# Attention with the feed-forward part one tile later, the context product turned, and a reordered state-space lead-in

**Profiler page.** One profiled execution on the slowest core, in us unless ns is written; L12 is line 12 of the kernel. 1 busy time (PEld: TensorE's weight loads), 2 busy tenths in 40 slices (PEclk: granted clock), 3 DMA queues, 4 the chain that ended last, 5 costly groups with the idle time before them and its releaser, 6 DMA issues. The chain is left out here.

```text
span 1689.7 us, 21662 instructions
## 1 busy us (share of the span) xinstructions
PE 1533.2 (91%) x8448; PEld 1172.6 (69%) x8448; DVE 712.2 (42%) x1454; ACT 383.4 (23%) x784; POOL 284.8 (17%) x400
## 2 busy tenths in 40 slices
PE   7888888987658888999999989999999999999999
PEld 3666666655447667787877767676778778787866
DVE  0233333331249797677677663273121212121213
ACT  1111111110255453443434312100111111111110
POOL 1000000000015433424142240123000000000003
PEclk9899999997768889999999989999999999999999
DMA  9422222600300000212212322585486868676644
GB/s 367 171 96 100 99 99 99 249 1 0 125 1 1 7 1 25 77 38 63 75 44 66 105 79 81 205 310 202 165 292 216 301 216 291 226 267 249 245 163 151
DMA packets 129689, 235.37 MB, mean 139 GB/s; under 512 B 8155, under 2 KB 40923, under 8 KB 125014
## 3 DMA queue, kind: packets, MB, share of 16 engines
q1 hardware_dynamic: 121654, 213.95, 35.7%
q0 software_dynamic: 4864, 15.21, 2.6%
q10 hardware_dynamic: 3104, 5.31, 0.8%
HBM read 217.08 MB, written 18.94 MB: 140 GB/s over the span
## 5 line engine op out<-in xcount | busy, mean ns | idle before, releaser
L1968 PEld LDWEIGHTS psC<-C_hTs,C_w 128*128 128x128 f32 x1536 | 209.3, 190 | 6.7 <-issue 6.7
L1968 PE MATMUL psC<-C_hTs,C_w 128*128 128x160 f32 x1536 | 212.1, 300 | 0.0
L2174 DVE TENSOR_TENSOR C_hTs<-C_sl,psC 128x160 f32<-128x160 f32 x128 | 41.1, 321 | 208.8 <-ACT C_sl L2044 208.8
L1061 PE MATMUL psB<-B_xmT,w_in_a 128*128 128x128 f32 x768 | 111.7, 283 | 11.1 <-ACT B_xmT L1307 11.1
L1976 PE MATMUL psC<-C_w,C_hTs 128*128 128x512 f32 x256 | 114.1, 598 | 0.9 <-DVE C_hTs L2174 0.8
L1061 PEld LDWEIGHTS psB<-B_xmT,w_in_a 128*128 128x128 f32 x768 | 100.2, 199 | 13.6 <-ACT B_xmT L1307 13.3
L2044 ACT ACTIVATE C_sl<-psC 128x160 f32<-128x160 f32 x128 | 38.8, 303 | 266.2 <-PE psC L1968 194.0
L1897 POOL DMA_INDIRECT C_gathered<-expert_rows,C_slot_i x16 | 16.7, 1044 | 477.7 <-DMA expert_rows<-C_gathered 473.1
L1976 PEld LDWEIGHTS psC<-C_w,C_hTs 128*128 128x128 f32 x256 | 47.3, 190 | 55.6 <-issue 54.6
L1199 PE MATMUL psB<-B_w2r,B_hT 128*128 128x512 f32 x128 | 77.8, 740 | 5.4 <-DVE B_hT L1642 4.5
L1006 POOL TENSOR_TENSOR B_vend<-B_v,ones 128x128 f32<-128x128 f32 x64 | 59.5, 930 | 117.6 <-DVE B_v L1578 117.6
(11 more groups left out here) (290 smaller groups left out, 2612.8 us busy)
## 6 DMA issues: line engine op xcount, KB each, us to landing
C_w<-in_ew SPq DMA_DIRECT2D x48, 1024.0 KB, 9.5
C_w<-in_ew SPq DMA_DIRECT2D x16, 2048.0 KB, 11.0
A_ctx_dk<-in_ctxT SPq DMA_DIRECT2D x16, 1024.0 KB, 6.7
A_ctx_kd<-in_ctx SPq DMA_DIRECT2D x16, 1024.0 KB, 6.8
B_w13r<-in_sw SPq DMA_DIRECT2D x64, 256.0 KB, 3.2
w_in_a<-in_ew SPq DMA_DIRECT2D x16, 1024.0 KB, 7.2
B_w2r<-in_sw SPq DMA_DIRECT2D x32, 256.0 KB, 3.7
C_w<-in_sw SPq DMA_DIRECT2D x8, 1024.0 KB, 16.1
```

The costliest lines, as they stand in the source:

```text
L1061: mm = nc.tensor.matmul(ps[:, B_XZ[j], a * P:(a + 1) * P], w_in[k][:, m * P:(m + 1) * P], xmT[:, k, :], start=(k == 0), stop=(k == KD - 1))
L1968: mm = nc.tensor.matmul(ps[:, 2 + m % 3, a * CAP:(a + 1) * CAP], w_of(q, a, k, m), xsT[q][:, k, :], start=(k == 0), stop=(k == KD - 1))
L2174: nc.vector.tensor_tensor(eT[q][:, m, :], sl[m % 2][:, 0:CAP], ps[:, 2 + m % 3, CAP:2 * CAP], ALU.mult).then_inc(s_e, 1)
```

**Old kernel.**

| what | value |
|---|---|
| median of three runs | 1691.39 us (1691.02 to 1692.36) |
| the profiled execution's own time, and its span | 1691.39 us, 1689.7 us |
| TensorE busy, over the span | 1533.2 us (91%) |
| TensorE busy in 100 to 140 us / 180 to 220 us (attention, steady) | 36.75 / 36.47 of 40 us, granted clock 1.00 |
| TensorE busy in 380 to 420 us (last tile of attention) | 31.65 of 40 us, granted clock 0.69 |
| TensorE busy in 420 to 460 / 460 to 500 us (lead-in) | 22.58 / 23.77 of 40 us, granted clock 0.74 / 0.70 |
| VectorE busy in 420 to 460 / 500 to 550 us | 11.39 of 40 / 47.58 of 50 us |

**Computes.**

```python
def attention_part(x, context, ...):                 # E = 512, one head, 512 context rows per sequence
    z = self_attn(x, Wq1, Wk1, Wv1)                  # causal, with a length from energy[:, 0] != 0
    x = layer_norm(x + z, ln1_g, ln1_b)
    energy = einsum('bqd,bkd->bqk', x @ Wq2, context @ Wk2)
    lengths = sum(energy[:, 0] != 0, axis=-1)
    score = softmax(where(kidx >= lengths, -inf, energy) / sqrt(32), axis=-1)
    z = einsum('bqk,bkd->bqd', score, context @ Wv2)
    x = layer_norm(x + z, ln2_g, ln2_b)
    z = relu(x @ fc1_w + fc1_b) @ fc2_w + fc2_b
    return layer_norm(x + z, ln3_g, ln3_b)

def state_space_part(x, ...):                        # 1024 inner channels
    xe, z = split(x @ W_in, 2)
    xc = silu(conv_b + causal convolution of xe with 4 taps)
    dt_raw, Bm, Cm = split(xc @ W_xproj)
    dt = softplus(dt_raw @ W_dt + b_dt)
    y = scan(xc, dt, exp(A * dt_cum), Bm, Cm) + xc * D_skip
    y = y * silu(z)
    y = (y - mean) * rsqrt(var + eps) * ln_g + ln_b
    return y @ W_out

# third part: shared feed-forward and 16 routed experts (two per row); the change leaves it alone
```

**Patch.** In attention the feed-forward part of tile t - 1 runs in step t, with banks (`B_F`, `B_Y`) and a copy of x2 (`x2b`, with the bias already added by GpSimd) of its own. The context product is turned: the probabilities are stationary and 512 columns of the context move, in eight matmuls. Its rows are copied out by ScalarE, transposed by TensorE and copied again. The values and the attend product of tile t + 1 now stand ahead of the cross values of tile t. VectorE does the first norm of tile t + 1 before the second norm of tile t. The loops over pairs of tiles are written out. In the lead-in of the state-space part the projections of tile 0 go to four banks, the silu of tile 0 no longer stands behind the offset product, and the offset product and the scaling of the weights come after the projections of tile 1. VectorE waits for the channel constants only ahead of the convolution.

```diff
@@ -130,8 +130,9 @@
 
         ps = ctx.enter_context(nc.psum_tensor("psA", [P, 8, 512], F32))
 
-        B_TR, B_V, B_E, B_LEN = 0, 1, 2, 3
-        B_E2, B_C, B_Z, B_LEN2 = 4, 5, 6, 7
+        B_TR, B_V, B_E = 0, 1, 2
...
@@ -169,9 +170,11 @@
         pr2T = sb("pr2T", [P, KS, P])
         cT = pr2T
         x2 = sb("x2", [P, D])
+        x2b = sb("x2b", [P, D])
+        c_row = pr2
         uT = sb("uT", [P, KD, P])
         hT = uT
-        x3 = msk2
+        x3 = x2b
 
         bst = [sb(f"bst{n}", [P, 6]) for n in range(4)]
         mv = [sb(f"mv{n}", [P, 2]) for n in range(4)]
...
@@ -303,26 +307,36 @@
                 rsqrt(1, 0)
                 rsqrt(0, 1)
 
+            def biased(t):
+                pool.wait_ge(s_x2, t + 1)
+                if t > 0:
+
+                    pool.wait_ge(s_done, t)
+                nc.gpsimd.tensor_tensor(x2b[:], x2[:], fc2_b[:], ALU.add).then_inc(s_x2b, 1)
+
+            def prologue():
+                rsqrt(0, 0)
+                rsqrt(1, 0)
+                rsqrt(0, 1)
+                pool.wait_ge(s_w["rest"], 16 * 5)
+
             def step(t, q, more):
-                rsqrt(2, t)
+                if t >= 2:
+                    rsqrt(3, t - 2)
+                if t >= 1:
+                    biased(t - 1)
                 if more:
                     rsqrt(1, t + 1)
+                rsqrt(2, t)
+                if t + 2 < NT:
                     rsqrt(0, t + 2)
-                rsqrt(3, t)
-
-            def last(t, q, more):
-
-                rsqrt(2, t)
-                if more:
-                    rsqrt(1, t + 1)
-                rsqrt(3, t)
-
-            prologue()
-            with nc.gpsimd.Fori(0, NT // 2 - 1) as g:
-                step(2 * g, 0, True)
-                step(2 * g + 1, 1, True)
-            last(NT - 2, 0, True)
-            last(NT - 1, 1, False)
+
+            def last():
+                rsqrt(3, NT - 2)
+                biased(NT - 1)
+                rsqrt(3, NT - 1)
+
+            steps(prologue, step, last)
 
         @block.tensor
         def _(pe):
...
@@ -410,17 +425,19 @@
                     mm = nc.tensor.transpose(ps[:, B_E2, b * P:(b + 1) * P], pr2[:, b * P:(b + 1) * P], c["ident"][:])
                 mm.then_inc(s_pT_mm[1], 1)
 
-            def contexts(t, q, h):
-                if h == 0:
-                    pe.wait_ge(s_pT[1], t + 1)
-                    pe.wait_ge(s_kd[q], 16 * (t - q) + 32)
-                for m in range(KD):
-                    for b in range(KS):
-                        o = m * P + h * L
-                        mm = nc.tensor.matmul(ps[:, B_C, o:o + L], ctx_kd[q][:, h, b, m * P:(m + 1) * P],
-                                              pr2T[:, b, h * L:(h + 1) * L], start=(b == 0), stop=(b == KS - 1))
-                if h == 1:
+            def contexts(t, q, bs):
+                pe.wait_ge(s_pT[1], t + 1)
+                pe.wait_ge(s_kd[q], 16 * (t - q) + 32)
+                for b in bs:
+                    for h in range(2):
+                        mm = nc.tensor.matmul(ps[h * L:(h + 1) * L, B_C, :], pr2T[:, b, h * L:(h + 1) * L],
+                                              ctx_kd[q][:, h, b, :], start=(b == 0), stop=(b == KS - 1))
+                if KS - 1 in bs:
                     mm.then_inc(s_c_mm, 1)
+
+            def contexts_transposed(t):
+                pe.wait_ge(s_crow, t + 1)
+                transposes(B_C, c_row, s_cT_mm)
 
             def cross_values(t):
                 pe.wait_ge(s_c, t + 1)
@@ -430,18 +447,24 @@
 
             def x2_transposed(t):
                 pe.wait_ge(s_x2, t + 1)
-                transposes(B_C, x2, s_tr2)
+                if t > 0:
+
+                    pe.wait_ge(s_h, 4 * t)
+                transposes(B_F, x2, s_tr2)
 
             def hidden(t):
                 pe.wait_ge(s_uT, t + 1)
-                widths_out(B_C, fc1, uT, s_f1_mm)
-
-            def feed_forward(t):
+                widths_out(B_F, fc1, uT, s_f1_mm)
+
+            def feed_forward(t, ks):
                 pe.wait_ge(s_h, 4 * t + 4)
-                for k in range(KD):
-                    nc.tensor.matmul(ps[:, B_Z, :], hT[:, k, :], fc2[:, k, :], start=(k == 0), stop=False)
-                nc.tensor.matmul(ps[:, B_Z, :], c["ones"][0:1, :], fc2_b[0:1, :], start=False,
-                                 stop=True).then_inc(s_z3, 1)
+                if t > 0:
+
+                    pe.wait_ge(s_ownx, 2 * t - 1)
+                for k in ks:
+                    mm = nc.tensor.matmul(ps[:, B_Y, :], hT[:, k, :], fc2[:, k, :], start=(k == 0), stop=(k == KD - 1))
+                if KD - 1 in ks:
+                    mm.then_inc(s_z3, 1)
 
             def prologue():
 
...
@@ -465,33 +488,45 @@
 
             def step(t, q, more):
                 cross_energies(t, q)
+                if t > 0:
+                    x2_transposed(t - 1)
                 if more:
                     xn_transposed(t + 1)
-                keys_that_count(1, B_LEN2, t)
+                keys_that_count(1, t)
                 if more:
                     queries(t + 1)
                 cross_probabilities_transposed(t)
                 if more:
                     energies(t + 1)
-                contexts(t, q, 0)
+                contexts(t, q, (0, 1))
                 if more:
-                    keys_that_count(0, B_LEN, t + 1)
-                contexts(t, q, 1)
+                    keys_that_count(0, t + 1)
+                contexts(t, q, (2, 3))
+                if t > 0:
+                    hidden(t - 1)
+                contexts_transposed(t)
                 if more:
                     probabilities_transposed(t + 1)
+                    values(t + 1)
+                    attend(t + 1)
                 cross_values(t)
-                if more:
-                    values(t + 1)
-                x2_transposed(t)
-                if more:
-                    attend(t + 1)
-                hidden(t)
+                if t > 0:
+                    feed_forward(t - 1, (0,))
                 if more:
                     x1_transposed(t + 1, 1 - q)
+                if t > 0:
+                    feed_forward(t - 1, (1,))
+                if more:
                     cross_queries(t + 1)
-                feed_forward(t)
-
-            steps(nc.tensor, prologue, step)
+                if t > 0:
+                    feed_forward(t - 1, (2, 3))
+
+            def last():
+                x2_transposed(NT - 1)
+                hidden(NT - 1)
+                feed_forward(NT - 1, range(KD))
+
+            steps(prologue, step, last)
 
...
@@ -518,10 +553,14 @@
                 act.wait_ge(s_pT_mm[0], t + 1)
                 nc.scalar.copy(pr1T[:], ps[:, B_E, 0:P]).then_inc(s_pT[0], 1)
 
+            def context_rows(t):
+                act.wait_ge(s_c_mm, t + 1)
+                nc.scalar.copy(c_row[:], ps[:, B_C, :]).then_inc(s_crow, 1)
+
             def relu(t):
                 act.wait_ge(s_f1_mm, t + 1)
                 for m in range(KD):
-                    nc.scalar.activation(hT[:, m, :], ps[:, B_C, m * P:(m + 1) * P], ACT.Relu,
+                    nc.scalar.activation(hT[:, m, :], ps[:, B_F, m * P:(m + 1) * P], ACT.Relu,
                                          bias=fc1_b[:, m:m + 1]).then_inc(s_h, 1)
 
             def prologue():
@@ -538,26 +577,32 @@
                 act.wait_ge(s_w["rest"], 16 * 5)
 
             def step(t, q, more):
+                if t > 0:
+                    copy_of(s_tr2, t, uT, B_F, s_uT)
                 if more:
                     copy_of(s_tr, 2 * t + 3, tT, B_TR, s_tT)
                 softmax(1, t)
                 if more:
                     copy_of(s_q_mm, 2 * t + 3, q1T, B_TR, s_q)
                 copy_of(s_pT_mm[1], t + 1, pr2T, B_E2, s_pT[1])
+                context_rows(t)
                 if more:
                     softmax(0, t + 1)
-                copy_of(s_c_mm, t + 1, cT, B_C, s_c)
+                if t > 0:
+                    relu(t - 1)
+                copy_of(s_cT_mm, t + 1, cT, B_C, s_c)
                 if more:
                     probabilities(t + 1)
-                copy_of(s_tr2, t + 1, uT, B_C, s_uT)
-                relu(t)
-                if more:
                     copy_of(s_tr, 2 * t + 4, tT, B_TR, s_tT)
                     copy_of(s_q_mm, 2 * t + 4, q2T[1 - q], B_TR, s_q)
 
-            steps(nc.scalar, prologue, step)
-
-        OWN_F, OWN_B = 5, 7
+            def last():
+                copy_of(s_tr2, NT, uT, B_F, s_uT)
+                relu(NT - 1)
+
+            steps(prologue, step, last)
+
+        OWN_F, OWN_B, OWN_X = 5, 5, 2
 
         @block.vector
         def _(dve):
...
@@ -651,6 +696,10 @@
                 nc.vector.reciprocal(rinv[1][:], rsum[1][:]).then_inc(s_ownb, 1)
                 dve.wait_ge(s_ownb, OWN_B * t + 4)
                 dve.wait_ge(s_z2, t + 1)
+                if t > 0:
+
+                    dve.wait_ge(s_tr2, t)
+                    dve.wait_ge(s_x2b, t)
```

(180 more changed lines are left out.)

8 lines of the change are left out of this document (4 added, 4 removed).

**Outcome.** Run time went down by 5.6%.

The changed kernel took 1597.24 us (median of four runs, 1594.65 to 1600.26); beside it the kernel before took 1691.2 us. The ratio is 0.9444, with an interval from 0.9422 to 0.9466. The prediction was 1641 us with a range from 1630 to 1656 us: the side was right, the gain of 94 us is nearly twice the 50 us that were forecast, and the time is outside the range.

The account below looks back on a forecast made before the run. The prediction took TensorE to bound attention, in eight steps of 40 us, about 36 us of each busy. Work 34 us, order 4 us and lead-in 12 us summed to 50 us, so 1641 us, range 1630 to 1656 us.

Parts of the forecast that it names:

- TensorE sets the time of attention: Attention stage: TensorE is the bound, in eight steps of 40 us each, of which it is busy about 36 us.
- Work: Attention, first term: turned context product with four more transposes, and no bias matmul, take 4.3 us off each step, 34 us in eight.
- Order: Attention, second term: tile 6's feed-forward part moves into the last step, where TensorE idles; the first has none; 4 us more.
- Lead-in: State-space lead-in, third term: tile 0's silu follows its convolution at once, the projection waits one more block; 12 us earlier.
- The strongest case for slower: Attention steps bound by waits through masks and softmax, lead-in gain handed back to VectorE: about 1697 us; chance of slower 0.02.

**Why the forecast fell short of the gain.**

The main cause of the measured outcome, a gain of 94 us (1691 to 1597 us): TensorE sets the time of attention, and the change takes both its work and its waits there. From one step to the next it took 44.0 us, now 35.8 us; of these 8.2 us, 5.4 us are busy time and 2.8 us idle time. Attention as a whole, with its start, gave 71 us by the two traces and the lead-in 23 us. With single parts put back, the kernel lost 20.3 us with the old lead-in and 26.3 us with the old context product. What is left, 47 us if these two add up, goes to the new order in attention together with what comes with it: the bias that left TensorE, the first step without a feed-forward part, and the written-out loops.

Point by point:

- **TensorE sets the time of attention.** Right. The forecast gave a step 40 us; it was 44 us, with 39.5 us of them busy. A stretch of 240 us with six cross energies in it had been read as six steps, and it held five and a half.
- **Work: 34 us for the turned product and the bias, 4.3 us a step.** The sizes of the products held. The turned product took 3.87 us (forecast 3.65 us) in place of 7.45 us, its transposes 0.6 us. Put back alone, the old form cost 2.7 us in each full step and 9.7 us in the last one, 26.3 us in all by the times; with about 1.1 us a step for the bias, 35 us. That this comes so near to 34 us is in part luck: a full step gave less for the product than the forecast's 3.2 us, and the last one three times as much, because the clock was slow there. And it is worth this only in the new order. In the old order the turned product, put in alone, gave 10.5 us, and none of it in the seven steps before the last, which took 306.5 us with it and 306.6 us without it.
- **Order: 4 us. This is the step that failed.** The forecast counted the feed-forward part that moves from the first step into the last, where TensorE idles, and let the waits come out even: some of 0.5 to 0.7 us gone, one of 0.7 us new. That move came about as said: the first step got 10.6 us shorter, the next six 8.2 us each, and with the context product in its old form the last one took 53.3 us with a feed-forward part more, against 52.8 us before. What failed is the 4 us for the whole order. If the turned product (26.3 us), the lead-in (20.3 us) and the bias (about 9 us, an estimate from 1.1 us a step) are taken from the 94 us, some 38 us are left for it and the loops. With the product turned and the old lead-in in both kernels, the step from the old order to the new one, with the bias and the loops, was worth 64 us (1681.4 to 1617.5 us). In six steps the waits came to 27.2 us before and to 10.5 us after. The largest, 1.5 to 2.1 us a step for the cross mask, had been on the list of TensorE's waits and was not followed back. It hung on VectorE: in one step the cross energies ended at 153.5 us, but VectorE was in the third norm of the tile whose second feed-forward product had just ended, and began to count the keys at 155.48 us. With that norm taken one tile later, and two sets of transposes over the count of the keys, the wait is gone, and 0.56 us of wait for another copy stand in its place. With the deferred feed-forward part and the context product in its old form, idle time was already down from 4.5 to 1.74 us a step, as in the changed kernel: the order did it, not the turned product.
- **The clock was left out.** In the kernel before, the granted clock over steps 0 to 6 was 0.98, and the queries behind the mask's wait ran slow in three of the six steps (5.45 us instead of 3.8 us; the clock's two levels are 1.2 and 2.4 GHz). In the new order it was 1.00. In the kernel with only the product turned it was 0.95: the work that was saved came back as slow products and 1.1 us of new wait. The Trainium skill, "TensorE: Matmul & The Clock Gate", Part 1, says that TensorE's default state is the throttled one, and that activity releases it. The trace agrees in the direction: with the values moved away from before the norm, 1.10 us of attend product became 1.92 us behind a wait of 4.2 us.
- **Last step.** The forecast had nothing there beyond the 4.3 us of each step. It gave 9.2 us, since the old context product ran at the slow clock in it, 13.9 us for 64 records, and the turned one needs 5.7 us. In the old order, too, most of the turned product's gain was here, 7.6 of 10.5 us.
- **Lead-in: 12 us.** Right in the mechanism, short in size: it gave 20.3 us by the times and 22.7 us by the traces. The silu of tile 0 came 17.2 us earlier after the end of attention. The projection behind it and the time steps then ran at the full clock (1.91 and 2.05 us in place of 3.70 and 3.75 us), so VectorE began with the softplus of tile 0 18.6 us earlier. In ScalarE's list the copy of tile 1's input no longer stood behind the softplus of tile 0, so its projections began before it, and the convolution of tile 1 began 23.2 us earlier, and VectorE, which is busy from there to the loop, gave 0.5 us of it back. The forecast had counted only the first of these three. About 3 of the 22.7 us came with the new attention and not with the reordering.
- **The strongest case for slower**, that new copies and transposes turn the steps into a chain of waits, did not come in the changed kernel, but waits can do it: with the product turned in the old order and the values moved ahead of the transposes the kernel took 1706.67 us, 15 us more than before, with 9.1 us of idle TensorE a step. The 1697 us that the forecast gave for this case follow from 5 us a step (40 us) against the 34 us saved and the lead-in's gain handed back; 5 us a step beyond the savings, as it was worded, would be 1731 us.
- **The loops.** The forecast gave them nothing. Written out in the kernel before they gave 12 us; put back into steps 2 to 5 of the changed kernel they cost nothing that can be told from its spread (1599.3 against 1597.2 us). Their cost came with gaps in VectorE's chain (0.15 us in a step, 0.58 us in every other one), where TensorE waited for that chain; more of it was queries at the slow clock (4.9 us) than the wait itself (2.6 us).

The Trainium skill, "TensorE: Matmul & The Clock Gate", section "Back-to-back issue gap", says that in a stream of weight loads and matmuls both set the spacing, and that for a small matmul its moving columns alone give too low a figure. The trace agrees: 64 columns took 115 ns a record (3.68 us for 32) and 128 columns 117 ns (3.73 us for 32), and the turned product, with 512 columns behind one load, took half the time.

What stays open: of the 5.4 us of busy time a step, the product is 2.7, the bias 1.2 and the queries at the slow clock 0.8 us; 0.7 us are not assigned. Nor is the spread of the changed kernel (1594.65 to 1600.26 us): in the profile of the kernel with the loops put back, a run of 1601.81 us, the state-space loop took 493.9 us where it took 486.6 us in the changed kernel's run of 1594.65 us, with the same instructions. The deferral and the new place of the values, attend and first norm were only run together, so their shares of the waits that went are not known. The product turned in the old order was run only with the loops in place, so how much of its missing gain is due to their gaps is not known either.

**What to carry to other kernels.**

Where an engine is 90% busy, price its idle tenth too: sum its table of waits over one full step, follow each wait to the instruction that ends it, and ask which of the new order's instructions will lie over it. Work that is taken out from between two waits can come back as wait and as a slower clock, and gains only once something else covers them; here the same turned product was worth 10.5 us in the old order and 26.3 us in the new one. Take the length of a step from two starts of the same instruction, not from a count of records in a window.

**What had not been expected of the hardware.**

Writing out the loops gave 12 us on 1692 us, and gaps of 0.15 and 0.58 us between instructions of VectorE that follow on each other went away with them. And a wait as short as 1.5 to 2.0 us ahead of TensorE's queries was followed, in three of six steps, by a product at half the clock, 1.6 us longer; in another step it ran at the full clock behind a wait of 2.1 us.
